# Moving the three mixed tiles of a top-2 expert layer, and spacing their weight loads

**Trace summary.** One profiled execution on the slowest core, in us unless ns is written; L12 is line 12 of the kernel. 1 busy time (PEld: TensorE's weight loads), 2 busy tenths in 40 slices (PEclk: granted clock), 3 DMA queues, 4 the chain that ended last, 5 costly groups with the idle time before them and its releaser, 6 DMA issues.

```text
span 749.4 us, 16340 instructions
## 1 busy us (share of the span) xinstructions
PE 689.1 (92%) x5286; PEld 555.2 (74%) x5293; DVE 373.5 (50%) x1133; ACT 306.5 (41%) x807; POOL 336.9 (45%) x471
## 2 busy tenths in 40 slices
PE   4889999998999999998899998999999999999991
PEld 2457666666758999997676654899896999699781
DVE  3578777887566745443888858212113211321310
ACT  3346666665544433321566531333232233233230
POOL 6333333343116655433468650654544554455421
PEclk9999999999999999999999989999999999999997
DMA  6985666565767999933344543679996566454411
GB/s 206 189 178 107 126 117 122 119 121 108 238 227 264 372 372 376 373 105 100 68 68 76 136 140 127 185 179 322 299 274 133 151 175 178 78 148 114 110 26 14
DMA packets 155207, 127.76 MB, mean 170 GB/s; under 512 B 51409, under 2 KB 144764, under 8 KB 155130
## 3 DMA queue, kind: packets, MB, share of 16 engines
q1 hardware_dynamic: 145322, 114.20, 54.4%
q0 software_dynamic: 9808, 12.60, 8.1%
HBM read 164.02 MB, written 24.26 MB: 251 GB/s over the span
## 4 chain that ended last, share of the span: by engine, by line
PE 37%; DVE 5%; SPq 3%; DMA 3%; issue 2%; POOL 1%; ACT 1%; DVEq 0%; POOLq 0%; ACTq 0%
PE e_HP L1275 13%; PE e_Y L1313 12%; PE c_DN L2201 2%; PE e_HP L1291 1%; PE e_Y L1327 1%; DMA out<-e_yo,d_table 1%; PE e_HP L908 1%; PE c_U L2168 1%; DVE rows_sb L2397 1%; PE e_T L1262 1%; PE c_AT L2184 1%; DMA e_lcol<-top_par 1%; SPq L2480 1%; PE c_DN L908 1%; SPq L2467 1%
## 5 line engine op out<-in xcount | busy, mean ns | idle before, releaser
L1358 ACT ACTIVATE w_down<-e_HP,e_col 128x128 f32<-128x128 f32 x256 | 72.8, 368 | 142.5 <-PE e_HP L1275 142.5
L1275 PEld LDWEIGHTS e_HP<-e_rT,w_up 128*128 128x128 f32 x1024 | 118.5, 192 | 5.2 <-issue 3.0
L1275 PE MATMUL e_HP<-e_rT,w_up 128*128 128x128 f32 x1024 | 120.4, 276 | 1.4 <-DVE e_rT L1380 0.9
L1313 PE MATMUL e_Y<-w_down 128*128 128x256 f32 x512 | 115.7, 379 | 0.0
L1456 POOL DMA_INDIRECT out<-e_yo,d_table x38 | 61.3, 1613 | 117.0 <-DVE e_yo L1412 76.6
L1313 PEld LDWEIGHTS e_Y<-w_down 128*128 128x128 f32 x512 | 94.9, 190 | 11.6
L527 DVE TENSOR_REDUCE a_nm<-S 128x2 f32<-128x512 f32 x128 | 83.3, 683 | 30.7 <-PE S L643 30.1
L1409 DVE TENSOR_TENSOR e_yo<-e_Y,e_b2b 128x256 f32<-128x256 f32 x35 | 14.8, 424 | 161.0 <-PE e_Y L1313 140.9
L383 ACT ACTIVATE a_pexp<-S 128x1024 f32<-128x1024 f32 x64 | 64.9, 1016 | 31.8 <-PE S L661 31.5
L1020 PEld LDWEIGHTS e_HP<-e_rT,w_up 128*128 128x128 f32 x512 | 59.5, 192 | 2.2 <-DVE e_rT L1076 1.5
L1020 PE MATMUL e_HP<-e_rT,w_up 128*128 128x128 f32 x512 | 60.0, 275 | 1.0 <-DVE e_rT L1076 1.0
(11 more groups left out here) (388 smaller groups left out, 1296.8 us busy)
## 6 DMA issues: line engine op xcount, KB each, us to landing
w_up<-L_ffn_w_in SPq DMA_DIRECT2D x38, 1024.0 KB
w_down<-L_ffn_w_in SPq DMA_DIRECT2D x32, 1024.0 KB
w_up<-L_ffn_W_in SPq DMA_DIRECT2D x16, 1024.0 KB, 9.5
w_down<-L_ffn_W_in SPq DMA_DIRECT2D x16, 1024.0 KB, 11.8
scr<-a_parts SPq DMA_DIRECT2D x51, 128.0 KB
e_b2b<-L_ffn_b_in SPq DMA_DIRECT2D x48, 128.0 KB, 7.0
x_sb<-L_ffn_w_in SPq DMA_DIRECT2D x6, 1024.0 KB
ctx_sb<-L_ffn_w_in SPq DMA_DIRECT2D x6, 1024.0 KB
```

The costliest lines, as they stand in the source:

```text
L1275: m = e.matmul(HP[i % 2][:, j, :], w1[:, s, k, P * j:P * j + P], rT[:, r, k, :], start=(k == 0), stop=(k == 1))
L1313: m = e.matmul(Y[r][:, 0:D], hT[:, r, j, :], w2[:, s, j, :], start=(j == 0), stop=(j == NJ - 1))
L1358: m = e.activation(hT[:, r, j, :], HP[i % 2][:, j, :], ACT.Gelu, bias=col[:, n % 4, j:j + 1])
```

**Old kernel.**

| what | value |
|---|---|
| time, median of 3 runs (lowest, highest) | 752.8 us (751.99, 755.3) |
| the profiled execution: its time, its span | 751.11 us, 749.4 us |
| TensorE busy, mean granted clock | 689.1 us (92%), 0.979 |
| VectorE, ScalarE, GpSimd busy | 373.5, 306.5, 336.9 us |
| first and last up product of the top-2 layer start | 472.84 us, 722.96 us |
| up products of slots 28 and 29 start (full tiles, one behind the other) | 692.95 us, 700.19 us |
| up product of the third mixed tile, behind slot 29, starts | 707.53 us |
| DMA traffic in 695.4 to 697.4, 697.4 to 699.4, 699.4 to 701.4 us | 337, 304, 62 GB/s |
| small loads of the first mixed tile: first issued; its up product starts | 554.24 us, 566.33 us |

**Computes.**

```python
B, L, D, I, E, K = (2, 512, 256, 1024, 8, 2)          # here x is (8, 256, 256)
...
top_w, top_idx = jax.lax.top_k(logits, K)
top_w = jax.nn.softmax(top_w, axis=-1).astype(hidden_states.dtype)
...
out = jnp.zeros_like(hidden_states)
for e in range(E):
    h = _layernorm(hidden_states, ln_g[e], ln_b[e])
    h = jax.nn.gelu(jnp.einsum('bld,di->bli', h, w1[e]) + b1[e], approximate=False)
    h = jnp.einsum('bli,id->bld', h, w2[e]) + b2[e]
    out = out + combine[..., e:e + 1] * h
...
x = x + jnp.tanh(g_ffn[1]) * _L1_ffn_ref(...)
```

**Patch.** The mixed tiles take their place behind the full tiles 15, 22 and 28 in place of 12, 21 and 29. The lane loads, which came one behind each of eight consecutive full tiles, get lists: for the first mixed tile one behind each of 3, 4, 6, 7, 9, 10, 12 and 13; for the second and third, six and eight of them come in pairs behind one tile.

```diff
-MIXED_AFTER = (12, 21, 29)
-LANES_FROM = (4, 13, 22)
+MIXED_AFTER = (15, 22, 28)
+LANES_BEHIND = ((3, 4, 6, 7, 9, 10, 12, 13), (16, 16, 17, 18, 18, 19, 20, 20), (23, 23, 24, 24, 25, 25, 26, 26))
...
                 def lane_weights(r):

                     for c in range(MIXED):
-                        i = r - LANES_FROM[c]
-                        if 0 <= i < 2 * LANES:
+                        for i in [i for i, m in enumerate(LANES_BEHIND[c]) if m == r]:
                             if c == 0 and i == 0:
                                 K["lanes_known"](e)
                             k, second = i % LANES, i // LANES
```

**Effect.** Slower: a run takes 0.72% more time than it did.

The changed kernel takes 756.44 us (750.74 to 758.04, 17 runs), the kernel before, timed beside it, 750.43 us (747.56 to 755.3, 17 runs): a ratio of 1.0072, interval 1.005 to 1.0093. It is slower, by about 5.4 us (0.0072 x 750.4); the medians differ by 6.0 us. The profiled execution took 756.48 us, its span is 754.7 us.

The account below looks back on a forecast made before the run. TensorE was taken to work nearly all the time, so only the few gaps and the end could change. 3.0 us back and 2.7 us lost nearly cancel: 752.5 us, within 750.3 and 755.0.

Parts of the forecast that it names:

- the forecast ones (2.7): Costs summed to 2.7 us: 0.9 us at the third mixed tile and 1.8 us for slot 28's down weights.
- The size of the lateness: SyncE needs 6.9 us a tile with one skipped lane load, 8.4 with two, over TensorE's 7.25.
- Over 3 us late: Four tiles in a row with paired lane loads make SyncE over 3 us late for the third mixed tile.
- The 0.9 us made of it: Cost at the third mixed tile from SyncE's lateness, where the slack is about 1 us: 0.9 us.
- The down weights of tile 28: Issued about 12 us after the first small load, landing in 6 us, wanted at about 16 us: 1.8 us lost.
- The end: Mixed tile's second add no longer delays slot 30's, which moves from 732.9 to 731.9 us: 1.0 us back.
- The first mixed tile: Free tiles between its lane loads let SyncE catch up on the small loads: about 1.0 us back.
- two waits at up products: At an up weight load near 543 us, SyncE's catching up gives 0.3 us back.
- The second mixed tile: It should lose its 0.7 us wait for rows.
- just in time: The estimate leaves SyncE just in time at the second mixed tile, so its 0.7 us wait should go.
- the right way to the other side: SyncE's lateness grows past the count, delaying both late mixed tiles and slot 28's weights: 757 us; slower by over 0.5%: 7%.

**Why the prediction was wrong.**

The forecast was 752.5 us, within 750.3 and 755.0; the changed kernel took 756.44 us, the kernel before 750.43.

The main cause of the loss is two parts of the change together. The lane loads in pairs behind tiles 23 to 26 make SyncE, which issues every load in order, late when it comes to tile 28. And with the third mixed tile behind 28, the up weights of tile 28 (a new expert's), the mixed tile's twelve small loads and the down weights of tile 28 stand there in this order, each issued behind the one before. TensorE, which never waits there in the kernel before, then waits for up weights, rows or down weights of tile 28 and the mixed tile, and behind some of these waits its clock falls to half. In the profiled execution this cost 9.6 us: 2.1 and 2.6 of waiting, 1.7 and 3.1 of slow products.

The loss is gone when either part is undone. With the third mixed tile alone put back behind 29 and the pairs kept, the kernel took 750.36 us, ratio 1.0007 (0.9979 to 1.0035) to the kernel before. With the place behind 28 kept, but its lane loads one behind each of tiles 23 to 26 and the last four behind 28, it took 749.25 us, ratio 0.9988 (0.9953 to 1.0022). What the change does to the first two mixed tiles is not needed for the loss: with only the third one's part of the change the kernel took 757.45 us, ratio 1.0101 (1.0037 to 1.0164).

The two questions, pairs and place, by the length of the layer (first up product to last add) in one profile each, and by the time:

| third mixed tile | one lane load a tile, four of eight ahead of tile 28's weights | in pairs, all eight ahead of them |
|---|---|---|
| behind 29 | 264.3 us, ratio 0.9998 | 268.0 us, ratio 1.0007 |
| behind 28 | 262.2 us, ratio 0.9988 | 271.8 and 268.5 us, ratios 1.0072 and 1.0065 |

(Kernel before: 264.9 us. All four have the first two mixed tiles as changed.) With single loads the place behind 28 costs nothing, as no product of tile 28 waited. With pairs it is the worse one (1.0072 and 1.0065, for 1.0007): there the down weights of tile 28 stand behind twelve small loads that are late. The times tell only paired loads behind 28 from the kernel before. The smaller differences, such as the 3.1 us that the layer is longer with pairs and the tile behind 29, rest on one profile each; the time there shows no loss beyond 0.35%.

Point by point:

- **Clock and speed.** The forecast counted only idle time. In the changed kernel's profile TensorE was idle 2.12 and 2.63 us and the two products behind took 1.7 and 3.1 us more, at a granted clock of 0.50: the slow products cost as much as the gaps. With unused matmuls put in front of both the same products took 3.73 and 3.61 us, though the up weights were little late in that execution. This term was left out: 4.8 us, of the 6.9 us by which the profile's costs (9.6) are above the forecast ones (2.7). (The Trainium skill, page "TensorE: Matmul & The Clock Gate", Part 1, says that the engine's clock is gated to half unless activity releases it; the clock of 0.50 behind the gaps agrees.)
- **The up weights of tile 28.** The forecast saw that tile 28 begins a new expert, but priced only its down weights; the sum held no term for the up weights, which the same lateness delays. They went out 5.3 us later against tile 27 than before (3.9 behind, for 1.4 ahead) and made the first gap. This is the step that failed first, 3.8 us in the profile (2.1 of waiting, 1.7 at the lower clock) where the sum has nothing: it stopped at the mixed tile, and did not ask what else stands in the queue behind the delay.
- **The size of the lateness.** A tile with two lane loads was put at 8.4 us against 7.25; three such steps measured 8.49, 8.45 and 8.20 us: this was right. "Over 3 us late" for the small loads was too little: in the kernel before they go out 1.75 us after the up product of the full tile they are issued at begins (694.70 and 692.95), in the changed one 7.1 us (689.35 and 682.27), so 5.3 later. The 0.9 us made of it does not follow either: over 3 us late, less about 1 us of slack, leaves over 2. The mixed tile's own wait for rows was 0 in one profile of the changed kernel and 2.71 us in the other.
- **The down weights of tile 28.** The forecast had them wait 1.8 us behind the twelve small loads; 2.6, 1.5 and 1.5 us were measured with paired loads. But the forecast laid it on the place, and with single loads in the same place it was 0.
- **What is given back.** The end gave 1.2 us for 1.0 forecast (13.6 us from the last up product to the last add, for 14.8), and 13.4 to 13.6 in every profile with the tile behind 28. The first mixed tile waited 0.2 us for 1.0, and two waits at up products, 0.3 us as forecast and 0.2 us, went too. The latter is less certain: three other profiles with the first mixed tile as changed have a wait of 0.4 to 0.6 us at some other up product.
- **The second mixed tile.** It was to lose its 0.7 us of waiting. In six profiles with its loads in pairs it waited 0.4, 0.4, 2.2, 2.3, 2.95 and 3.3 us, 1.9 on average: the forecast had SyncE "just in time" there, and it is not. With its old loads and place it waited 0.7 us in the kernel before and not at all in the run with only the third tile's part of the change.

The sum was thus 3.0 back and 2.7 lost, where the profile has 2.8 back and 9.6 lost. The forecast named the right way to the other side, a lateness larger than it counted, but gave it too small a chance.

**What to carry to other kernels.**

When one queue issues everything in order, work out for every load behind an added one, not only for the one in view, when it goes out and when it is wanted; the large loads at a change of weights are the first to look at. A second optional load in one period costs SyncE time even when its transfer is skipped (1.5 us here), and a period longer than the consumer's adds up until an idle period comes. A gap on TensorE of 2 us or more should be priced with the slow products that may follow it, here 1.7 us behind 2.1 and 3.1 behind 2.6.

**What the runs showed of the hardware that was not expected.**

- Gaps of 2.12, 2.63, 2.70, 2.95 and 3.29 us were followed by stretches at a clock of 0.50 or windows between 0.50 and 0.60; gaps of 2.18, 2.25 and 2.71 us in other executions were not, nor was any of 1.5 us or less. What decides between them stays open.
- A wait at one product can take another's place: where the second mixed tile waited 2.2 to 3.3 us, SyncE was only 2.1 us behind at tile 28, in place of 3.9 to 4.2 where, with the same paired loads in front of tile 28, it waited 0.4 us or not at all. One profile shows one of these forms, so the loss had to be read from the times of many executions, with the length of the layer beside them.
